# Four LayerNorm squares issued on ScalarE in place of GpSimd, in a two-layer sandwich network on 8 cores

## The chip, the cores and the metric

One Trainium2 chip, all 8 cores. Each core computes two of the 16 sequences (2048 tokens of width 1024) by itself; the cores exchange nothing. The metric is the device time in microseconds of the slowest core. In what follows PE is TensorE, DVE is VectorE, ACT is ScalarE, POOL is GpSimd and SP is SyncE, which issues DMAs.

## The reference

Two layers, each of an attention-like part and a feed-forward part, and each part stands between two LayerNorms (over the 1024 features), the second of them added to the stream:

```python
def _layernorm(x, axis=-1, eps=1e-5):
    m = jnp.mean(x, axis=axis, keepdims=True)
    v = jnp.var(x, axis=axis, keepdims=True)
    return (x - m) / jnp.sqrt(v + eps)
...
    # --- layer 0 (sandwich) ---
    x = x + _layernorm(_L0_attn_ref(_layernorm(x, axis=-1), ...), axis=-1)
    x = x + _layernorm(_L0_ffn_ref(_layernorm(x, axis=-1), ...), axis=-1)
    # --- layer 1 (sandwich) ---
    x = x + _layernorm(_L1_attn_ref(_layernorm(x, axis=-1), ...), axis=-1)
    x = x + _layernorm(_L1_ffn_ref(_layernorm(x, axis=-1), ...), axis=-1)
```

`_L0_attn_ref` is a recurrence over time (RWKV: keys, values and a gate from three 1024x1024 products, a running maximum and two running sums, then an output product). `_L0_ffn_ref` rounds its weights to -1, 0 and 1, multiplies 1024 to 4096, applies gelu, a LayerNorm over the 4096, and multiplies back to 1024. The second layer is causal attention with 16 heads and a product with small gated additions.

## The kernel before

The kernel is one program of four phases, laid one behind the other. Features lie on the partitions, tokens along the free dimension. A small scheduler of its own (`Prog`) records every operation with what it reads and writes. Each engine then runs its operations in the order in which the code recorded them; a wait is placed where an operation reads or overwrites what another engine or a DMA produced or still reads, and an engine's `drain` where it depends on its own earlier operation. So the order on an engine is the order of the text, and an operation that waits holds up all that stands behind it on its engine.

Phase 1 (`emit_phase1`, the recurrence) runs over 16 tiles of 256 tokens. Its steps for a tile are `stA` (load x, cast it to bf16 in `xb`, L415, square it into `sqx`, L417, LayerNorm statistics, apply them, mix with the token before), `stB` (three products), `stCa`, `stCb`, `stCc` (the recurrence, which ends in a multiplication on DVE, L592, and one on POOL, L594, that gives `rw`) and `stD` (output product L606, evacuated to `xb2` by L613, square into the same `sqx`, L616, statistics, apply, and a DMA that adds the result to x1, L627). The order is written out by hand. In the steady state one turn is:

```python
        if i > 0:
            stD(order[i - 1])
        if i + 1 < NTT:
            stB(order[i + 1])
        stCa(ti)
        stCb(ti)
        stCc(ti)
        if i + 2 < NTT:
            stA(order[i + 2])
```

so that the first part of tile i+2 follows the end of the recurrence of tile i, and the output product of tile i comes behind both. `sqx` is one buffer: `stA` writes the shifted tile into it too (L427, L431), and the mixing on POOL and DVE (L449) reads it before L616 may write it again.

The statistics (`emit_ln_stats`) are the same chain everywhere: 8 products with a column of ones sum the tile (L368, in phase 2 L798), 8 more sum the squares (L373, L804), three small DVE operations form mean and variance (L378, L381, L384; L809, L812, L815), ACT takes Ln and Exp (L387, L391; L818, L822), one product spreads both numbers over the partitions (L395, L826), and two ACT copies bring them to SBUF.

Phase 2 (`emit_phase2`) first rounds the weights, then runs over 16 tiles of 256 tokens. `stA2` loads and casts (L848), squares (L850), takes the statistics and applies them. `stF2` is the product to 4096 (L865) with 16 gelu evacuations on ACT (L872). `stH2` squares all of `hb` into `h2b` on POOL (L878, 8192 elements a partition), takes the statistics over 4096 and applies them on DVE (L883, L888, L893). `stC2` is the product back (L907), evacuation (L914), cast (L917), square (L919), statistics, and the result's DMA to x2 (L931). The order of a turn is `stH2(ti)`, `stC2(ti)`, `stF2(ti+1)`, `stA2(ti+2)`, so that L850 of tile ti+2 stands on POOL ahead of L878 of tile ti+1.

Phases 3 and 4 (the second layer) square on ACT already (L1061, L1489, L1497, L1580) and are not touched.

Of the kernel before, what the change touches and what calls it, by code (L numbers as in the profile page):

```python
# [8 lines left out]
AF = mybir.ActivationFunctionType  # L9
# [230 lines left out]
def emit_phase1(nc, P, A, dram, pb):  # L240
# [28 lines left out]
    xb, xbB = A.alloc("p1_xb", 128, EC * TT, BF16)  # L269
    sqx, sqxB = A.alloc("p1_sqx", 128, EC * TT, BF16)  # L270
# [20 lines left out]
    xb2, xb2B = A.alloc("p1_xb2", 128, EC * TT, BF16)  # L291
    xb2C = [P.buf("sbuf", xb2B.start + g * 2 * TT * 2,
                  xb2B.start + (g + 1) * 2 * TT * 2, f"p1_xb2_g{g}") for g in range(4)]
    sqx2, sqx2B = sqx, sqxB
# [16 lines left out]
    for (hb, hbuf), (sb, sbuf) in (((wk_h, wk_b), (wkb, wkbB)),  # L311
# [5 lines left out]
                out=ap3(d, 0, [[EC * 1024, 128], [1024, EC], [1, 1024]]), in_=s),  # L317
# [85 lines left out]
    def stA(ti):  # L403
        tt, s = divmod(ti, BL)
        t0 = tt * TT
        xt, xtB = xin[ti % 2]
        src = x_h.ap()[s].rearrange("(c p) t -> p c t", p=128)[:, :, t0:t0 + TT]
        P.dma("sync", lambda e, d=xt, sr=src: e.dma_start(
                out=ap3(d, 0, [[EC * TT, 128], [TT, EC], [1, TT]]), in_=sr),
              reads=[x_b], writes=[xtB], tag=f"x_ld{ti}")  # L410
        xdst = x1_h.ap()[s].rearrange("(c p) t -> p c t", p=128)[:, :, t0:t0 + TT]
        P.dma("gpsimd", lambda e, xt=xt, d=xdst: e.dma_start(
                out=d, in_=ap3(xt, 0, [[EC * TT, 128], [TT, EC], [1, TT]])),
              reads=[xtB], writes=[x1_subs[s * 8 + t0 // 256]], tag=f"x_cp{ti}")
        P.op("scalar", lambda e, xt=xt: e.copy(out=xb[:, :], in_=xt[:, :]),  # L415
             reads=[xtB], writes=[xbB], tag=f"xb{ti}")
        P.op("gpsimd", lambda e: e.tensor_mul(out=sqx[:, :], in0=xb[:, :], in1=xb[:, :]),  # L417
             reads=[xbB], writes=[sqxB], tag=f"sq{ti}")
        emit_ln_stats(xb, xbB, sqx, sqxB, stat, statB, muB, muBB, rstdB, rstdBB,
                      4, 5, f"ln1_{ti}")  # L420
        P.op("vector", lambda e, xt=xt: e.tensor_tensor(
                out=v3(s1), in0=v3(xt), in1=b3(muB), op=ALU.subtract),
             reads=[xtB, muBB], writes=[s1B], tag=f"lnsub{ti}")
        P.op("vector", lambda e: e.tensor_tensor(
                out=v3(xln), in0=v3(s1), in1=b3(rstdB), op=ALU.mult),
             reads=[s1B, rstdBB], writes=[xlnB], tag=f"lnmul{ti}")
        P.op("scalar", lambda e, s=s: e.copy(  # L427
                out=ap3(sqx, 0, [[EC * TT, 128], [TT, EC], [1, 1]]),
                in_=ap3(carry[("xc", s)], 0, [[EC, 128], [1, EC], [0, 1]])),
             reads=[carryB[("xc", s)]], writes=[sqxB], tag=f"xx0_{ti}")  # L430
        P.op("scalar", lambda e: e.copy(  # L431
                out=ap3(sqx, 1, [[EC * TT, 128], [TT, EC], [1, TT - 1]]),
                in_=ap3(xln, 0, [[EC * TT, 128], [TT, EC], [1, TT - 1]])),
             reads=[xlnB], writes=[sqxB], tag=f"xxs_{ti}")
        P.op("vector", lambda e, s=s: e.tensor_copy(
                out=carry[("xc", s)][:, :],
                in_=ap3(xln, TT - 1, [[EC * TT, 128], [TT, EC]])),
             reads=[xlnB], writes=[carryB[("xc", s)]], tag=f"xcu_{ti}")
        P.op("vector", lambda e: e.tensor_sub(out=s1[:, :], in0=xln[:, :], in1=sqx[:, :]),
             reads=[xlnB, sqxB], writes=[s1B], tag=f"diff{ti}")  # L440
        for (tm, tmB, dst, dstB, nm, eng, sc) in (
                (tmk, tmkB, xkb, xkbB, "k", "vector", s2),
                (tmv, tmvB, xvb, xvbB, "v", "gpsimd", s3),
                (tmr, tmrB, xrb, xrbB, "r", "vector", s2)):
            scB = s2B if sc is s2 else s3B
            P.op(eng, lambda e, tm=tm, sc=sc: e.tensor_tensor(
                    out=v3(sc), in0=v3(s1), in1=cb3(tm), op=ALU.mult),
                 reads=[s1B, tmB], writes=[scB], tag=f"xm{nm}{ti}")
            P.op(eng, lambda e, dst=dst, sc=sc: e.tensor_add(  # L449
                    out=dst[:, :], in0=sc[:, :], in1=sqx[:, :]),  # L450
                 reads=[scB, sqxB], writes=[dstB], tag=f"xa{nm}{ti}")
# [145 lines left out]
    def stD(ti):  # L597
        tt, s = divmod(ti, BL)
        t0 = tt * TT
        xt, xtB = xin[ti % 2]  # L600
        rw_, rwB_ = rwb[ti % 2]
        for cc in range(EC):
            bank = 3
            col = (cc % 2) * TT
            for dc in range(EC):
                P.op("tensor", lambda e, cc=cc, dc=dc, bank=bank, col=col, rw_=rw_: e.matmul(  # L606
                        pb[bank][0][:, col:col + TT],
                        wob[:, dc * 1024 + cc * 128: dc * 1024 + cc * 128 + 128],
                        rw_[:, dc * TT:(dc + 1) * TT],
                        start=(dc == 0), stop=(dc == EC - 1)),  # L610
                     reads=[wobB, rwB_], writes=[pb[bank][1]], tag=f"mmo{ti}_{cc}_{dc}")
            if cc % 2 == 1:
                P.op("scalar", lambda e, cc=cc, bank=bank: e.copy(  # L613
                        out=xb2[:, (cc - 1) * TT:(cc + 1) * TT], in_=pb[bank][0][:, 0:2 * TT]),
                     reads=[pb[bank][1]], writes=[xb2C[cc // 2]], tag=f"evo{ti}_{cc}")
        P.op("gpsimd", lambda e: e.tensor_mul(out=sqx2[:, :], in0=xb2[:, :], in1=xb2[:, :]),  # L616
             reads=[xb2B], writes=[sqx2B], tag=f"aosq{ti}")
        emit_ln_stats(xb2, xb2B, sqx2, sqx2B, stat2, stat2B, muB2, muB2B,
                      rstdB2, rstdB2B, 6, 7, f"ln2_{ti}")
        P.op("vector", lambda e: e.tensor_tensor(  # L620
                out=v3(s1), in0=v3(xb2), in1=b3(muB2), op=ALU.subtract),
             reads=[xb2B, muB2B], writes=[s1B], tag=f"posub{ti}")
        P.op("vector", lambda e: e.tensor_tensor(
                out=v3(s1), in0=v3(s1), in1=b3(rstdB2), op=ALU.mult),
             reads=[s1B, rstdB2B], writes=[s1B], tag=f"pomul{ti}")
        dst = x1_h.ap()[s].rearrange("(c p) t -> p c t", p=128)[:, :, t0:t0 + TT]
        P.dma("gpsimd", lambda e, d=dst: e.dma_start(  # L627
                out=d, in_=ap3(s1, 0, [[EC * TT, 128], [TT, EC], [1, TT]]),
                accum_op=ALU.add),
              reads=[s1B], writes=[x1_subs[s * 8 + t0 // 256]], tag=f"x1_st{ti}")  # L630
# [38 lines left out]
def emit_phase2(nc, P, A, dram, pb):  # L669
# [32 lines left out]
    xb, xbB = A.alloc("p2_xb", 128, EC * TT, BF16)  # L702
    sqx, sqxB = A.alloc("p2_sqx", 128, EC * TT, BF16)
# [136 lines left out]
    def stA2(ti):  # L840
        s, tt = divmod(ti, NT // BL)
        t0 = tt * TT
        xt, xtB = xin[ti % 2]
        src = x1_h.ap()[s].rearrange("(c p) t -> p c t", p=128)[:, :, t0:t0 + TT]
        P.dma("sync", lambda e, d=xt, sr=src: e.dma_start(
                out=ap3(d, 0, [[EC * TT, 128], [TT, EC], [1, TT]]), in_=sr),
              reads=[x1_subs[s * 8 + t0 // 256]], writes=[xtB], tag=f"p2xld{ti}")
        P.op("scalar", lambda e, xt=xt: e.copy(out=xb[:, :], in_=xt[:, :]),  # L848
             reads=[xtB], writes=[xbB], tag=f"p2xb{ti}")
        P.op("gpsimd", lambda e: e.tensor_mul(out=sqx[:, :], in0=xb[:, :], in1=xb[:, :]),  # L850
             reads=[xbB], writes=[sqxB], tag=f"p2sq{ti}")
# [47 lines left out]
    def stC2(ti):  # L899
# [3 lines left out]
        for dc in range(EC):  # L903
# [9 lines left out]
            if dc % 2 == 1:  # L913
                P.op("scalar", lambda e, dc=dc, bank=bank: e.copy(  # L914
                        out=xout[:, (dc - 1) * TT:(dc + 1) * TT], in_=pb[bank][0][:, 0:2 * TT]),
                     reads=[pb[bank][1]], writes=[xoutC[dc // 2]], tag=f"p2pe{ti}_{dc}")
        P.op("scalar", lambda e: e.copy(out=xb[:, :], in_=xout[:, :]),  # L917
             reads=list(xoutC), writes=[xbB], tag=f"p2ob{ti}")
        P.op("gpsimd", lambda e: e.tensor_mul(out=sqx[:, :], in0=xb[:, :], in1=xb[:, :]),  # L919
             reads=[xbB], writes=[sqxB], tag=f"p2osq{ti}")  # L920
        emit_ln_stats(xb, xbB, sqx, sqxB, EC, f"p2l3_{ti}")
        P.op("vector", lambda e: e.tensor_tensor(out=v3(s1, EC), in0=v3(xout, EC),
# [3 lines left out]
                                                 in1=b3(rstdB, EC), op=ALU.mult),  # L926
# [802 lines left out]
```

How the kernel before makes its waits and increments, by code:

```python
        def replay(ename, eng):  # L175
            for (o, needs_drain, ww) in streams[ename]:
                if needs_drain:
                    eng.drain()
                for key, val in ww:
                    eng.wait_ge(sems[key], val)
                ins = o.emit(eng)
                if o.kind == "dma":
                    ins.then_inc(sems[("dma", o.skey)], 16)
                elif o.inc_needed:
                    ins.then_inc(sems[("eng", o.eng)], 1)
            finals = {}
            for o in dma_by_queue[ename]:
                finals[o.skey] = skey_cnt[o.skey]
            for sk, v in finals.items():
                eng.wait_ge(sems[("dma", sk)], v)
```

## Time and profile before

| | us |
|---|---|
| three timed runs | 8810.75, 8950.28, 8979.88 (median 8950.28) |
| the profiled execution, by its own clock | 8790.22 |
| its span on core 2, from the first to the last instruction | 8788.7 |
| spans of the other cores | 8770.3 to 8786.7 |
| busy in the span: PE, DVE, ACT, POOL | 4472.4, 3236.1, 2599.1, 1437.0 |

Phase 1 fills the span to about 2345 us, phase 2 (the rounding of the weights first, its tiles from about 2730) to about 4985, phases 3 and 4 the rest. The busy times are sums over the whole span, and no engine is busy for more than 51% of it; the time is set by chains of operations on different engines. The profile and all rows are those of core 2, the slowest.

### The profile page before, as it was taken

Reading aid. Unit: us, or ns where it says so; the run is one execution under the profiler, and the core shown is the slowest. Engines: PE = TensorE matmul, PEld = TensorE weight load, DVE = VectorE, ACT = ScalarE, POOL = GpSimd, SP = SyncE. Lnnn points to the kernel's source line nnn. Section 1 sums busy time; section 2 is a strip of 40 time slices with the busy share of each in tenths; the row PEclk is TensorE's granted clock in tenths of the full one; section 3 lists DMA queues with packets and bytes.
Section 4 is the critical chain, followed back from the end, with each engine's and each line's share of the span. In section 5 each row is a group of like instructions: output and inputs, shape, how many; then the busy total and the mean of one; then the engine's idle time right before and its main releaser. Section 6 shows DMA issues by size and latency. Waiting matters only on the chain.

```text
span 8788.7 us, 63212 instructions; the slowest of 8 cores (8770.3 to 8788.7 us)
## 1 busy us (share of the span) xinstructions
PE 4472.4 (51%) x20980; PEld 2239.5 (25%) x21044; DVE 3236.1 (37%) x3110; ACT 2599.1 (30%) x3532; POOL 1437.0 (16%) x822
## 2 busy tenths in 40 slices
PE   0433423423212666666565578356575745556575
PEld 0322212212101544444354333011121211111121
DVE  0555555555334343443434233322303042331303
ACT  0222222222242111111111122245353524435353
POOL 0333333333200111111111100011010101001010
PEclk9656656666655777777777788566666665666666
DMA  9100111100231000000000221301000011101000
GB/s 129 29 24 20 29 24 20 29 19 15 71 119 59 20 10 20 10 20 20 10 20 10 67 91 59 93 18 43 27 17 28 16 53 29 33 11 39 28 15 11
DMA packets 136329, 308.63 MB, mean 35 GB/s; under 512 B 9488, under 2 KB 66832, under 8 KB 133456
## 3 DMA queue, kind: packets, MB, share of 16 engines
q0 software_dynamic: 48160, 128.23, 6.9%
q1 hardware_dynamic: 87856, 176.37, 6.7%
q8 instruction: 180, 2.95, 0.1%
q14 instruction: 133, 1.09, 0.0%
HBM read 247.98 MB, written 109.18 MB: 41 GB/s over the span
## 4 chain that ended last, share of the span: by engine, by line
PE 41%; DVE 26%; ACT 14%; issue 6%; POOL 5%; DMA 2%; another core or an unknown queue 2%; DVEq 2%; POOLq 1%; ACTq 1%; SPq 0%
PE pb L865 6%; PE pb L1418 5%; PE pb L907 5%; PE pb L466 4%; PE pb L1397 4%; ACT p_ptb L1404 3%; DVE p_stat L812 2%; DVE p_s L888 2%; DVE p_s L883 2%; DVEq L178 2%; PE pb L1559 1%; PE pb L1478 1%; DVE p_hb L893 1%; PE pb L1077 1%
## 5 line engine op out<-in xcount | busy, mean ns | idle before, releaser
L1397 PE MATMUL pb<-p_qa,p_khw 65*128 65x512 bf16 x1280 | 615.6, 535 | 391.2 <-ACT p_ptb L1404 380.3
L1404 ACT ACTIVATE p_ptb<-pb 128x512 bf16<-128x512 f32 x1280 | 696.7, 593 | 358.2 <-PE pb L1397 314.1
L907 PE MATMUL pb<-p_hb,p_wpq 128*128 128x256 bf16 x4096 | 586.8, 295 | 332.8 <-DVE p_hb L893 332.8
L1408 POOL TENSOR_SCALAR_AFFINE_SELECT p_ptb<-p_ptb 128x512 bf16<-128x512 bf16 x512 | 302.8, 614 | 1758.3 <-ACT p_ptb L1404 1755.8
L1418 PE MATMUL pb<-p_ptb,p_vse 128*65 128x512 bf16 x1280 | 568.3, 593 | 26.5 <-POOL p_ptb L1408 26.1
L1441 DVE TENSOR_SCALAR p_rbc<-p_rbc 64x512 f32<-64x512 f32 x128 | 53.6, 419 | 1369.2 <-ACT p_rbc L1437 1369.2
L907 PEld LDWEIGHTS pb<-p_hb,p_wpq 128*128 128x128 bf16 x4096 | 417.0, 102 | 511.7 <-issue 455.9
L368 PE MATMUL pb<-p_xb,p_onesc 128*1 128x256 bf16 x256 | 45.7, 339 | 888.3 <-ACT p_xb L415 875.2
L865 PE MATMUL pb<-p_xln,p_wfq 128*128 128x256 bf16 x4096 | 486.1, 285 | 5.5 <-DVE p_xln L856 5.5
L809 DVE TENSOR_SCALAR p_stat<-pb 1x512 f32<-1x512 f32 x48 | 32.6, 679 | 1144.0 <-PE pb L804 1144.0
L865 PEld LDWEIGHTS pb<-p_xln,p_wfq 128*128 128x128 bf16 x4096 | 417.2, 102 | 94.1 <-issue 29.9
L1397 PEld LDWEIGHTS pb<-p_qa,p_khw 65*128 65x128 bf16 x1280 | 124.5, 105 | 870.2 <-issue 863.8
L606 PE MATMUL pb<-p_rw,p_wo 128*128 128x256 bf16 x1024 | 184.6, 357 | 229.1 <-POOL p_rw L594 137.5
L914 ACT COPY p_xout<-pb 128x512 f32<-128x512 f32 x64 | 37.5, 586 | 881.1 <-PE pb L907 881.1
L1418 PEld LDWEIGHTS pb<-p_ptb,p_vse 128*65 128x65 bf16 x1280 | 207.0, 162 | 324.0 <-issue 318.5
L919 POOL TENSOR_TENSOR p_sqx<-p_xb 128x2048 bf16<-128x2048 bf16 x16 | 57.6, 3600 | 1252.6 <-ACT p_xb L917 1173.6
L368 PEld LDWEIGHTS pb<-p_xb,p_onesc 128*1 128x1 bf16 x256 | 23.7, 98 | 906.6 <-issue 896.2
L826 PE MATMUL pb<-p_stat,p_onesr 1*128 1x512 f32 x96 | 83.1, 959 | 331.7 <-ACT p_stat L822 331.7
L872 ACT ACTIVATE p_hb<-pb 128x512 bf16<-128x512 f32 x256 | 152.9, 597 | 265.0 <-PE pb L865 264.8
L373 PE MATMUL pb<-p_sqx,p_onesc 128*1 128x256 bf16 x256 | 58.8, 409 | 330.3 <-POOL p_sqx L417 177.9
L878 POOL TENSOR_TENSOR p_h2b<-p_hb 128x8192 bf16<-128x8192 bf16 x16 | 221.3, 13831 | 22.1 <-PE pb L798 22.1
L606 PEld LDWEIGHTS pb<-p_rw,p_wo 128*128 128x128 bf16 x1024 | 123.3, 125 | 308.7 <-issue 270.6
(282 smaller groups left out, 8658.2 us busy)
## 6 DMA issues: line engine op xcount, KB each, us to landing
p_khw<-kh SPq DMA_DIRECT2D x160, 256.0 KB, 3.5
p_xin<-x SPq DMA_DIRECT2D x32, 1024.0 KB, 5.4
x<-p_xin POOLq DMA_DIRECT2D x32, 1024.0 KB, 5.1
x<-p_s POOLq DMA_DIRECT2D x16, 1024.0 KB, 10.0
p_qstg<-WfcT SPq DMA_DIRECT2D x8, 2048.0 KB, 8.1
p_qstg<-WprT SPq DMA_DIRECT2D x32, 512.0 KB, 3.7
p_xin<-x SPq DMA_DIRECT2D x8, 2048.0 KB, 7.9
p_x2t<-x SPq DMA_DIRECT2D x8, 2048.0 KB, 8.6
```

What stands on the lines that cost most here:

```text
L178: eng.drain()
L466: e.matmul(pb[bank][0][:, col:col + TT], wt[:, ec * 1024 + dc * 128: ec * 1024 + dc * 128 + 128], src_t[:, ec * TT:(ec + 1) * TT], start=( ...
L606: P.op("tensor", lambda e, cc=cc, dc=dc, bank=bank, col=col, rw_=rw_: e.matmul(pb[bank][0][:, col:col + TT], wob[:, dc * 1024 + cc * 128: ...
L812: P.op("vector", lambda e: e.tensor_mul(out=stat[0:1, 2 * TT:3 * TT], in0=stat[0:1, 0:TT], in1=stat[0:1, 0:TT]), reads=[statB], writes=[st ...
L865: P.op("tensor", lambda e, hc=hc, ec=ec, bank=bank, col=col: e.matmul(pb[bank][0][:, col:col + TT], wfq[:, ec * HFF + hc * 128: ec * HFF + ...
L878: P.op("gpsimd", lambda e: e.tensor_mul(out=h2b[:, :], in0=hb[:, :], in1=hb[:, :]), reads=list(hbC), writes=[h2bB], tag=f"p2hsq{ti}")
L883: P.op("vector", lambda e, off=off: e.tensor_tensor(out=v3(s1, EC), in0=ap3(hb, off, [[HC * TT, 128], [TT, 8], [1, TT]]), in1=b3(muB, EC), ...
L907: P.op("tensor", lambda e, dc=dc, hc=hc, bank=bank, col=col: e.matmul(pb[bank][0][:, col:col + TT], wpq[:, hc * D + dc * 128: hc * D + dc ...
L1397: P.op("tensor", lambda e, h=h, km=km, kb=kb, bank=bank: e.matmul(pb[bank][0][:, 0:QB], kb[0:65, km * 128: km * 128 + 128], qa[0:65, h * Q ...
L1404: P.op("scalar", lambda e, pt=pt, bank=bank: e.activation(out=pt[:, :], in_=pb[bank][0][:, 0:QB], func=AF.Exp), reads=[pb[bank][1]], write ...
L1408: P.op("gpsimd", lambda e, pt=pt, km=km, qb=qb: e.affine_select(out=pt[:, :], in_=pt[:, :], pattern=[[1, QB]], compare_op=ALU.is_ge, fill=0.0,
L1418: P.op("tensor", lambda e, h=h, km=km, pt=pt, nk=nk128, ob=ob: e.matmul(ob[0][0:65, 0:QB], vse[:, (km * H + h) * 65: (km * H + h) * 65 + 6 ...
```

## The change

In four places the square of a 128x2048 bf16 tile is issued on ACT as an activation with the function Square instead of on POOL as a multiplication of the tile with itself. Inputs, outputs and what is recorded as read and written stay the same. L878 stays on POOL.

```diff
-        P.op("gpsimd", lambda e: e.tensor_mul(out=sqx[:, :], in0=xb[:, :], in1=xb[:, :]),
+        P.op("scalar", lambda e: e.activation(out=sqx[:, :], in_=xb[:, :], func=AF.Square),
              reads=[xbB], writes=[sqxB], tag=f"sq{ti}")
...
-        P.op("gpsimd", lambda e: e.tensor_mul(out=sqx2[:, :], in0=xb2[:, :], in1=xb2[:, :]),
+        P.op("scalar", lambda e: e.activation(out=sqx2[:, :], in_=xb2[:, :], func=AF.Square),
              reads=[xb2B], writes=[sqx2B], tag=f"aosq{ti}")
...
-        P.op("gpsimd", lambda e: e.tensor_mul(out=sqx[:, :], in0=xb[:, :], in1=xb[:, :]),
+        P.op("scalar", lambda e: e.activation(out=sqx[:, :], in_=xb[:, :], func=AF.Square),
              reads=[xbB], writes=[sqxB], tag=f"p2sq{ti}")
...
-        P.op("gpsimd", lambda e: e.tensor_mul(out=sqx[:, :], in0=xb[:, :], in1=xb[:, :]),
+        P.op("scalar", lambda e: e.activation(out=sqx[:, :], in_=xb[:, :], func=AF.Square),
              reads=[xbB], writes=[sqxB], tag=f"p2osq{ti}")
```

The four are L417 and L616 in phase 1, L850 and L919 in phase 2, 16 times each. The rows on PE and DVE keep their order. On POOL, one turn of phase 1 (L594 is `rw`, L412 the DMA that copies x to x1, L446 and L449 the mixing of the next tile, L627 the DMA that adds to x1):

```order
 L594 TENSOR_TENSOR p_rw_72<-p_s_69,p_sr_64 128x2048
 L412 DMA x<-p_xin_52 128x8x256
-L417 TENSOR_TENSOR p_sqx<-p_xb 128x2048
-L446 TENSOR_TENSOR p_s_71<-p_s_69,p_tmv 128x2048
-L449 TENSOR_TENSOR p_xv<-p_s_71,p_sqx 128x2048
-L616 TENSOR_TENSOR p_sqx<-p_xb_74 128x2048
+L446 TENSOR_TENSOR p_s_71<-p_s_69,p_tmv 128x2048
+L449 TENSOR_TENSOR p_xv<-p_s_71,p_sqx 128x2048
 L627 DMA x<-p_s_69 128x8x256
 L526 TENSOR_TENSOR p_s_71<-p_s_70,p_v_63 128x2048
```

Both squares are gone from POOL; L417 had stood behind `rw` and the DMA. On ACT in the same phase (L583 is the last exponential of the recurrence, L415 the cast of x, L613 the four evacuations of the output product, L387 and L391 the Ln and Exp of the statistics):

```order
 L583 ACTIVATE p_s_71<-p_s_71 128x2048
 L415 CAST p_xb<-p_xin_52 128x2048
+L417 ACTIVATE p_sqx<-p_xb 128x2048
 L387 ACTIVATE p_stat<-p_stat,p_lnc 1x256
 L391 ACTIVATE p_stat<-p_stat,p_lnc 1x256
@@ -35,4 +38,5 @@
 L431 COPY p_sqx<-p_xln 128x8x255
 L613 CAST p_xb_74<-pb 128x512 x4
+L616 ACTIVATE p_sqx<-p_xb_74 128x2048
 L387 ACTIVATE p_stat<-p_stat,p_lnc 1x256
 L391 ACTIVATE p_stat<-p_stat,p_lnc 1x256
```

Each square now follows the cast or evacuation that makes its input, on the same engine. On POOL in phase 2 (L931 is the result's DMA of one tile and then of the next, L878 the square of `hb`):

```order
 L931 DMA x<-p_xin_107 128x8x256
-L850 TENSOR_TENSOR p_sqx<-p_xb 128x2048
-L878 TENSOR_TENSOR p_h2b<-p_hb 128x8192
-L919 TENSOR_TENSOR p_sqx<-p_xb 128x2048
+L878 TENSOR_TENSOR p_h2b<-p_hb 128x8192
 L931 DMA x<-p_xin_108 128x8x256
```

L878 has nothing ahead of it now but the DMA of the tile before.

## Rows read from the trace of the kernel before

**Rows 1.** The page's chain that ended last, shares by engine.

```profile
PE 41%; DVE 26%; ACT 14%; issue 6%; POOL 5%; DMA 2%; another core or an unknown queue 2%; DVEq 2%; POOLq 1%; ACTq 1%; SPq 0%
```

**Rows 2.** Waits of PE: who waited for whom, us in total, times, longest.

```profile
PE pb L373 <- POOL p_sqx L417: 177.9, 16, 12.7
PE pb L373 <- POOL p_sqx L616: 152.4, 16, 11.3
...
PE pb L804 <- POOL p_sqx L919: 44.6, 16, 3.1
PE pb L804 <- POOL p_sqx L850: 41.9, 16, 2.8
```

**Rows 3.** Timeline, phase 1, around L417 (start, duration, instruction, idle before).

```profile
1013.50 1.88 ACT L415 CAST p_xb<-p_xin 128x2048 bf16<-128x2048 f32 x1
...
1018.61 2.29 DVE L592 TENSOR_TENSOR p_s<-p_s,p_s 128x2048 f32<-128x2048 f32 x1 [4.82 <-POOL p_s L590]
1021.04 4.05 POOL L594 TENSOR_TENSOR p_rw<-p_s,p_sr 128x2048 bf16<-128x2048 f32 x1 [2.61 <-DVE p_s L592]
...
1025.99 3.62 POOL L417 TENSOR_TENSOR p_sqx<-p_xb 128x2048 bf16<-128x2048 bf16 x1
...
1031.73 0.68 DVE L378 TENSOR_SCALAR p_stat<-pb 1x512 f32<-1x512 f32 x1 [10.83 <-PE pb L373]
...
1032.99 0.41 DVE L384 TENSOR_TENSOR p_stat<-p_stat 1x256 f32<-1x256 f32 x1
```

**Rows 4.** Timeline, phase 1, the same turn around L616.

```profile
1046.80 5.70 POOL L446 TENSOR_TENSOR p_s<-p_s,p_tmv 128x2048 f32<-128x2048 f32 x1 [17.19 <-DVE p_s L439]
...
1049.12 5.52 DVE L449 TENSOR_TENSOR p_xk<-p_s,p_sqx 128x2048 bf16<-128x2048 f32 x1
...
1060.80 2.29 DVE L449 TENSOR_TENSOR p_xr<-p_s,p_sqx 128x2048 bf16<-128x2048 f32 x1
1063.23 3.60 POOL L616 TENSOR_TENSOR p_sqx<-p_xb 128x2048 bf16<-128x2048 bf16 x1 [4.67 <-DVE p_xr L449]
```

**Rows 5.** Timeline, phase 2, from the last gelu to the Ln of the statistics.

```profile
2922.18 0.60 ACT L872 ACTIVATE p_hb<-pb 128x512 bf16<-128x512 f32 x1 [1.15 <-PE pb L865]
...
2924.78 3.60 POOL L850 TENSOR_TENSOR p_sqx<-p_xb 128x2048 bf16<-128x2048 bf16 x1 [23.77 <-ACT p_xb L848]
...
2928.34 13.83 POOL L878 TENSOR_TENSOR p_h2b<-p_hb 128x8192 bf16<-128x8192 bf16 x1
...
2931.26 11.19 DVE L812 TENSOR_TENSOR p_stat<-p_stat 1x256 f32<-1x256 f32 x1
2942.52 0.41 DVE L815 TENSOR_TENSOR p_stat<-p_stat 1x256 f32<-1x256 f32 x1
```

**Rows 6.** Timeline, phase 2, around L919.

```profile
3018.79 1.90 ACT L917 CAST p_xb<-p_xout 128x2048 bf16<-128x2048 f32 x1
...
3020.83 1.03 PE L798 MATMUL pb<-p_xb,p_onesc 128*1 128x256 bf16 x8 [2.80 <-ACT p_xb L917]
3020.89 3.60 POOL L919 TENSOR_TENSOR p_sqx<-p_xb 128x2048 bf16<-128x2048 bf16 x1 [78.72 <-ACT p_xb L917]
...
3024.63 1.87 PE L804 MATMUL pb<-p_sqx,p_onesc 128*1 128x256 bf16 x8 [2.77 <-POOL p_sqx L919]
```

**Rows 7.** Timeline of ACT, phase 3: a cast and a Square behind it.

```profile
5304.64 3.61 ACT L1059 CAST p_xb<-p_xin 128x4096 bf16<-128x4096 f32 x1
5308.33 3.62 ACT L1061 ACTIVATE p_sqx<-p_xb 128x4096 bf16<-128x4096 bf16 x1
```

**Rows 8.** Groups of ACT by form: Squares of L1364, table loads (busy, mean ns, idle before).

```profile
L1364 ACT ACTIVATE p_qsq<-p_qa 64x2048 bf16<-64x2048 bf16 x32 | 61.1, 1910 | 3.2
...
L818 ACT ACT_TABLE_LOAD x16 | 20.5, 1283 | 298.3 <-DVE p_stat L815 298.3
...
L1380 ACT ACT_TABLE_LOAD x8 | 10.3, 1283 | 91.4 <-DVE p_qa L1375 91.4
```

**Rows 9.** Cores: span and mean granted TensorE clock.

```profile
core 2: 8788.7 us, clock 0.673
```

## The prediction

> **What bounds the kernel now.** I read the chain of work that ended last first [rows 1]: PE has 41% of it, DVE 26%, ACT 14% and POOL only 5%, so no engine is full and POOL looks unimportant. Then the waits of PE [rows 2]: the second half of the statistics, the products that sum the squares, waits for exactly the four squares of the change, 16 times each, 177.9 + 152.4 + 44.6 + 41.9 = 416.8 us. That is not the gain, since part of each wait would remain whatever makes the square. So I read the timeline of one turn of each phase, asking for each square what is ready before it and what is late behind it.
>
> In phase 1 [rows 3] the cast L415 is done at 1015.38, but L417 begins at 1025.99: POOL runs in order, and it first has to wait for the end of the recurrence (L592 on DVE, done 1020.90) and run L594 (to 1025.09) and issue a DMA. The square is 10.6 us late for a reason that has nothing to do with it, and the statistics and all that follows (the output product stands behind them on PE) wait. At L616 [rows 4] the case is different: its input has long been there, but it may not write sqx before the last reader, L449 on DVE, is done at 1063.09. Here the wait stays, and only the length of the square can change. In phase 2 [rows 5] L850 waits for the cast and then stands ahead of L878, the long square of hb, whose input was complete at 2922.78. L878 starts at 2928.34. At L919 [rows 6] nothing else is queued; the square follows the cast and PE waits for it.
>
> **The cost of a Square on ACT.** No row shows a 128x2048 Square. A 128x4096 one takes 3.62 [rows 7] and a 64x2048 one 1.91 [rows 8], so one of 128x2048 lies between 1.81 (half of the first) and 1.91; I take 1.91, the same free length. Between cast and Square on the same engine there is a gap of 5308.33 - 5308.25 = 0.08 [rows 7]. The Square is followed by PE after about 0.11, as L798 follows L917 (3020.69 to 3020.83, of which some is PE's own start) [rows 6]. On ACT the new instruction holds up nothing: behind it stand only the Ln and Exp of the same statistics, and the evacuations that come later are of products that PE issues behind these statistics anyway.
>
> **L417, 14 steady turns.** The Square runs 1015.46 to 1017.37; L368 is on PE until about 17.4, and L373 to about 19.4 (8 such products take 1.87 at the most, as L804 does [rows 6]). The next statistics operation on DVE, L378, stands behind L592 and starts at 1020.98, not at 1031.73 [rows 3]. It ends at 21.66. Now L381, a small operation with both inputs in SBUF, meets L594 on POOL, 1021.04 to 1025.09. The row to go by is L812 [rows 5]: it starts inside L878 and takes 11.19 us, to 2942.45, 0.28 behind the end of L878 (2942.17), where the same shape without POOL beside it takes 0.41, as L384 and L815 do [rows 3, 5]. L449 likewise takes 5.52 beside L446 and 2.29 alone [rows 4]. So L381 is held to 1025.09 + 0.28 = 1025.37, and L384 ends at 25.86 instead of 33.40: 7.54 us a turn. If L381 were not held it would end near 22.16 and L384 near 22.65, 3.2 us more. These are the two ends; the row says held. The output product's input rw is ready at 1025.09, before either. 14 x 7.54 = 105.6 us. What is late next is the recurrence itself, which sets L592.
>
> The Trainium skill has this as a rule (SBUF — State Buffer, Who interferes with whom): DVE and GpSimd share a port pair that is locked for a whole instruction, and a DVE instruction with two SBUF inputs waits for a GpSimd instruction that reads SBUF. By that rule the trace agrees, with 11.19 us for an operation of 0.41. With the rule the sum is the 247 us below, without it 292; it speaks against a part of what the change could bring, since the work that it sets free on DVE meets POOL's own.
>
> **L417, the first two tiles.** Only the length counts: on POOL 3.60 + 0.14 before it + 0.12 behind, on ACT 1.91 + 0.10 + 0.11, so 1.7 us each, 3.4 together.
>
> **L616, 16 times.** Start at 1063.2 as before, end at 65.1 in place of 66.83: 1.7 us, 27.2 together. The new wait of ACT is for L449 on DVE; what it covers on ACT is idle.
>
> **L850, 15 times** (in the last turn no L850 is ahead of L878). L878 starts 0.2 behind the last gelu (L919 starts 0.2 behind L917 [rows 6]), at 2922.98 in place of 2928.34: 5.36 us. All behind it moves along, because L812 ends with L878 and only then come L815, the Ln, and PE's products over hb and h2b. 15 x 5.36 = 80.4. The Square itself (to about 2926.6), L804 and L809 lie under L878, which now ends at 2936.8; if that cover were gone they would still be 1.7 us shorter than now. The first L850 (tile 0) gives 1.8.
>
> **L919, 16 times.** From the end of the cast to L804: 3.94 now (3020.69 to 24.63), 0.08 + 1.91 + 0.14 = 2.13 then: 1.8, 28.8 together. PE's idle time between L798 and L804 shrinks from 2.77 to 1.0 us. L798 runs at 1.03 and L804 at 1.87 for the same 8 products, so PE had fallen from its upper level (2.4 GHz) to its lower (1.2) between them; with the shorter gap L804 may still be fast. That is worth from 0 to 16 x 0.84 = 13 us, and as much again if the product behind it keeps the level. I take 0.
>
> **Sum.** 105.6 + 3.4 + 27.2 + 80.4 + 1.8 + 28.8 = 247 us. Phases 3 and 4 do not change. The profiled execution of 8790.2 becomes 8543. The timed runs shown lie 20.5 (lowest), 160 (median) and 190 us above the profiled execution; I put the prediction 20 above my sum, at 8563.
>
> **Rivals.**
>
> *A, L381 is not held by L594.* 14 x 3.2 = 45 us more gain, 8518. For it: L381 is issued only 0.7 us behind the start of L594, and the rows show the hold with other POOL instructions. Against: L446 is of the same kind as L594 and holds L449 [rows 4].
>
> *B, only the length counts.* If something else sets the end of each stretch, the queue position of L417 and L850 is worth nothing, and 64 squares give 1.75 each, 112 us: 8563 + 135 = 8698. For it: POOL has 5% of the chain [rows 1], and the gain of a change to an engine off the chain is often taken by the next chain. Against: between L592 and L378 DVE is idle for 10.83 us and waits through PE for L417 alone [rows 2, 3]; in phase 2 DVE waits inside L812 for L878 alone [rows 5].
>
> *C, Square needs a table load of its own.* A load takes 1.283 us [rows 8]. If Square could not run from the tables of Ln and Exp, each L616 and L919 would pay one before itself and one before Ln (32 x 2.57 = 82), each of 14 L417 one before its Ln (18; its own is hidden) and the first two both (5): 105 us back, 8668. For it: after gelu and Sigmoid other tables are in. Against: L1061 follows a cast and precedes Ln, and L1364 stands 32 times between the square roots of L1380, which load tables only 8 times [rows 8], once a block; so both sets hold Square.
>
> The Trainium skill (ScalarE: Activation LUTs, Table sets) says that cheap functions are in every set, naming relu, copy, identity and abs but not Square, and puts a switch at 2.66 us with its drain. By that price C would give back 218 us in place of 105, and an estimate from the page comes out at 8781; the table-load rows of this trace carry 1.283.
>
> *D, PE's clock falls.* The mean granted clock is 0.673 [rows 9]. PE holds 41% of the chain, 3600 us. If fewer pauses led to a lower mean, PE's part would grow with 0.673 over the new clock. At 0.60 that is 3600 x 0.122 = 438 us, more than the 247 gained: 8563 + 438 = 9001, slower. From 0.63 on the gain is used up. Against: in rows 6 the lower level follows idle time of PE, and the change takes idle time away.
>
> **How the numbers follow.** Forecast 0.76, A 0.08, B 0.07, C 0.06, D 0.03. About 2% is what a measurement of this kernel can tell from no change. From the profiled 8790.2 that is 176 us: the forecast (2.8%, or 2.6% with the 20 us on top) and A are beyond it, B (1.3% after subtracting 112) and C (142 us, 1.6%) within, D beyond it on the slow side. So faster 0.84, same 0.13, slower 0.03. The low end of the range is A without the 20 us (8498) and with 28 for a PE that stays fast, 8470; the high end is my sum with the spread of the timed runs, 8543 + 190 = 8733, which takes in B and C.
>
> **What would show it.** The timeline of after should have L373 of the steady turns at the heels of L368, L381 at about 3.6 us beside L594 (0.41 under A), L384 ending about 5 us behind L592 instead of 12.5; turns of phase 1 shorter by 9.2 and of phase 2 by 7.2 us; L878 starting 0.2 behind the last gelu; L616 still waiting for L449; the number of table loads unchanged (more under C); Squares of 1.9 us. It is wrong if turns shrink by 3.5 us only (B) or if the mean clock falls (D).

## The result and the profile after

| | kernel before | changed kernel |
|---|---|---|
| timed runs, median (lowest to highest), 10 each | 8949.21 (8787.24 to 9081.59) | 8673.59 (8546.71 to 8765.09) |
| timed again with experiment e9, 11 and 6 runs | 8889.05 (8787.37 to 8945.61) | 8638.64 (8570.57 to 8673.45) |
| profiled execution | 8790.22 | 8546.71 |
| span of core 2 | 8788.7 | 8543.8 |

The ratio is 0.979 with a 95% interval from 0.969 to 0.988 in the first comparison, and 0.973 from 0.966 to 0.980 in the second. Both leave out runs in which the cores of one die were disturbed, which is why neither ratio is that of the medians. The profiled executions differ by 243.5 us (2.8%; the sum on record said 247). So the gain is estimated at 2.1 and 2.7%. The first interval reaches from 1.2 to 3.1%, the second from 2.0 to 3.4%: the kernel is faster, but that it is faster by over 2% isn't shown beyond doubt.

The chain that ended last has lost two points of POOL and gained one each of PE and ACT, against [rows 1]. Page of the changed kernel (its slowest core is core 5):

```profile
PE 42%; DVE 26%; ACT 15%; issue 6%; POOL 3%; DVEq 2%; DMA 2%; another core or an unknown queue 2%; ACTq 1%; POOLq 1%; SPq 0%
```

The waits of PE in the changed kernel, core 5 (us in total, times, longest), those that answer to [rows 2] and the one that grew:

```profile
PE pb L395 <- ACT p_stat L391: 174.1, 32, 8.3
...
PE pb L373 <- ACT p_sqx L616: 110.3, 16, 7.9
```

The wait for L417 is gone from the list (177.9 before). That for L616 fell from 152.4 to 110.3 and no more. A wait has grown that was 104.5 before: L395, the product that spreads the statistics, now waits for them while L594 runs. The timeline of one turn of phase 1 on core 5 (start, duration, instruction, idle before) shows how, against [rows 3]:

```profile
961.53 1.88 ACT L415 CAST p_xb<-p_xin 128x2048 bf16<-128x2048 f32 x1
...
963.49 1.91 ACT L417 ACTIVATE p_sqx<-p_xb 128x2048 bf16<-128x2048 bf16 x1
963.55 1.86 PE L368 MATMUL pb<-p_xb,p_onesc 128*1 128x256 bf16 x8 [49.58 <-ACT p_xb L415]
965.54 1.87 PE L373 MATMUL pb<-p_sqx,p_onesc 128*1 128x256 bf16 x8
966.64 2.29 DVE L592 TENSOR_TENSOR p_s<-p_s,p_s 128x2048 f32<-128x2048 f32 x1 [4.82 <-POOL p_s L590]
968.85 0.67 DVE L378 TENSOR_SCALAR p_stat<-pb 1x512 f32<-1x512 f32 x1
969.08 4.05 POOL L594 TENSOR_TENSOR p_rw<-p_s,p_sr 128x2048 bf16<-128x2048 f32 x1 [2.61 <-DVE p_s L592]
969.61 3.79 DVE L381 TENSOR_TENSOR p_stat<-p_stat 1x256 f32<-1x256 f32 x1
...
973.48 0.41 DVE L384 TENSOR_TENSOR p_stat<-p_stat 1x256 f32<-1x256 f32 x1
```

L373 follows L368 at once and is done 1.4 us before DVE is free. L384 ends at 973.89, 4.96 behind the end of L592 (968.93), where it was 12.50: 7.54 us gained. L381 takes 3.79 us, to 0.27 behind the end of L594. The same turn at the second square, against [rows 4]:

```profile
1001.29 2.29 DVE L449 TENSOR_TENSOR p_xr<-p_s,p_sqx 128x2048 bf16<-128x2048 f32 x1
1003.73 1.91 ACT L616 ACTIVATE p_sqx<-p_xb 128x2048 bf16<-128x2048 bf16 x1 [6.99 <-DVE p_xr L449]
1005.78 1.87 PE L373 MATMUL pb<-p_sqx,p_onesc 128*1 128x256 bf16 x8 [7.87 <-ACT p_sqx L616]
```

It still waits for the last reader of sqx. Phase 2 of the changed kernel, same view, against [rows 5, 6]:

```profile
2730.94 1.90 ACT L917 CAST p_xb<-p_xout 128x2048 bf16<-128x2048 f32 x1
2732.92 1.91 ACT L919 ACTIVATE p_sqx<-p_xb 128x2048 bf16<-128x2048 bf16 x1
...
2734.97 1.87 PE L804 MATMUL pb<-p_sqx,p_onesc 128*1 128x256 bf16 x8 [0.96 <-ACT p_sqx L919]
...
2772.85 13.83 POOL L878 TENSOR_TENSOR p_h2b<-p_hb 128x8192 bf16<-128x8192 bf16 x1 [21.66 <-ACT p_hb L872]
2774.50 1.91 ACT L850 ACTIVATE p_sqx<-p_xb 128x2048 bf16<-128x2048 bf16 x1
...
2779.30 7.65 DVE L812 TENSOR_TENSOR p_stat<-p_stat 1x256 f32<-1x256 f32 x1
```

L878 now starts ahead of L850, and L812 waits for it 7.65 us in place of 11.19. L804 starts 4.03 us behind the start of the cast L917, which is 4.03 - 1.90 = 2.13 behind its end. The table loads (instructions that bring another set of functions into ACT) are as many as before in every group; that of L818 in the changed kernel, core 2:

```profile
L818 ACT ACT_TABLE_LOAD x16 | 20.5, 1283 | 190.0 <-DVE p_stat L815 190.0
```

**Where the 245 us of core 2 lie.** The first and last start of L594 and of L917 cut the span into pieces. For the changed kernel:

```profile
L594 POOL TENSOR_TENSOR p_rw<-p_s,p_sr x16: 4053/4054/4055, 353.8 to 2173.1; 128x2048 bf16<-128x2048 f32 x16
```

```profile
L917 ACT CAST p_xb<-p_xout x16: 1897/1897/1898, 2729.4 to 4720.1; 128x2048 bf16<-128x2048 f32 x16
```

and for the kernel before:

```profile
L594 POOL TENSOR_TENSOR p_rw<-p_s,p_sr x16: 4055/4056/4057, 353.5 to 2309.8; 128x2048 bf16<-128x2048 f32 x16
```

```profile
L917 ACT CAST p_xb<-p_xout x16: 1897/1899/1900, 2879.0 to 4965.1; 128x2048 bf16<-128x2048 f32 x16
```

| piece | before | after | gain | the prediction's terms there |
|---|---|---|---|---|
| start to first L594 | 353.5 | 353.8 | -0.3 | 3.4 |
| first to last L594 (phase 1) | 1956.3 | 1819.3 | 137.0 | 14 x 7.54 + 15 x 1.7 = 131 |
| last L594 to first L917 | 569.2 | 556.3 | 12.9 | 1.7 + 1.8 + 5.4 = 9 |
| first to last L917 (phase 2) | 2086.1 | 1990.7 | 95.4 | 14 x 5.36 + 15 x 1.8 = 102 |
| last L917 to the end | 3823.6 | 3823.7 | -0.1 | 1.8 |

Of the 137.0 us of phase 1 some 7 belong to core 2 of the kernel before, whose first two turns took 134.7 and 134.9 us; on the other cores the same piece shrank by 129.0 to 135.3 us. So the match with 131 is good to a few us and no better.

### The profile page after: what moved, and what is told of

Its sections match the earlier page's. It is cut to its first block, busy times and chain, and to the rows that moved or that the text cites. A ratio compares the mean times of both kernels' runs of the same rounds, so it can differ in the third digit from the quotient of the medians.

```text
span 8545.1 us, 63269 instructions; the slowest of 8 cores (8520.2 to 8545.1 us)
## 1 busy us (share of the span) xinstructions
PE 4479.9 (52%) x21044; PEld 2237.2 (26%) x21044; DVE 3229.4 (38%) x3110; ACT 2718.5 (32%) x3596; POOL 1204.1 (14%) x758
## 3 DMA queue, kind: packets, MB, share of 16 engines
q14 instruction: 132, 1.08, 0.0%
## 4 chain that ended last, share of the span: by engine, by line
PE 42%; DVE 26%; ACT 15%; issue 6%; POOL 3%; DVEq 2%; DMA 2%; another core or an unknown queue 2%; ACTq 1%; POOLq 1%; SPq 0%
PE pb L1418 6%; PE pb L907 5%; PE pb L865 5%; PE pb L466 4%; PE pb L1397 4%; ACT p_ptb L1404 3%; DVEq L178 2%; DVE p_s L888 2%; DVE p_s L883 2%; PE pb L1559 2%; PE pb L1478 2%; DVE p_stat L812 1%; PE pb L1077 1%; DVE p_hb L893 1%
## 5 line engine op out<-in xcount | busy, mean ns | idle before, releaser
L907 PE MATMUL pb<-p_hb,p_wpq 128*128 128x256 bf16 x4096 | 588.6, 295 | 333.2 <-DVE p_hb L893 333.2
L907 PEld LDWEIGHTS pb<-p_hb,p_wpq 128*128 128x128 bf16 x4096 | 417.8, 102 | 514.3 <-issue 457.5
L368 PE MATMUL pb<-p_xb,p_onesc 128*1 128x256 bf16 x256 | 45.5, 338 | 889.4 <-ACT p_xb L415 876.3
L878 POOL TENSOR_TENSOR p_h2b<-p_hb 128x8192 bf16<-128x8192 bf16 x16 | 221.3, 13834 | 760.5 <-ACT p_hb L872 738.3
L368 PEld LDWEIGHTS pb<-p_xb,p_onesc 128*1 128x1 bf16 x256 | 23.6, 98 | 907.8 <-issue 897.4
L931 POOL DMA_DIRECT2D x<-p_xin x16 | 14.7, 917 | 1538.4 <-DVE p_xin L928 1448.2
L826 PE MATMUL pb<-p_stat,p_onesr 1*128 1x512 f32 x96 | 84.1, 970 | 279.5 <-ACT p_stat L822 279.5
L1259 PE MATMUL pb<-p_xb,p_onesc 128*1 128x512 bf16 x192 | 84.3, 618 | 215.0 <-ACT p_xb L1495 137.1
```

The costliest lines, as they stand in the source:

```text
L878: P.op("gpsimd", lambda e: e.tensor_mul(out=h2b[:, :], in0=hb[:, :], in1=hb[:, :]), reads=list(hbC), writes=[h2bB], tag=f"p2hsq{ti}")
L907: P.op("tensor", lambda e, dc=dc, hc=hc, bank=bank, col=col: e.matmul(pb[bank][0][:, col:col + TT], wpq[:, hc * D + dc * 128: hc * D + dc ...
```

## The experiments

The lines below are of one profiled execution of each kernel. In several of these executions the mean clock of all cores was lower than the 0.673 of the profile before, and the spans were longer (e2: 0.658 to 0.670, 8782.6 to 8876.5 us where 27 us less than before was expected). So the terms are read from the pieces above and from the distance between two starts of the same line in neighbouring turns, its median over the 15 distances of a phase, on the core named. In every kernel but e2 and e10 at least four cores, the one named among them, agree with it to 14 us in both phases. Two starts of L917 in the kernel before, 139.95 us apart:

```profile
3298.66 1.90 ACT L917 CAST p_xb<-p_xout 128x2048 bf16<-128x2048 f32 x1
...
3438.61 1.90 ACT L917 CAST p_xb<-p_xout 128x2048 bf16<-128x2048 f32 x1
```

| kernel (core) | L594 first to last | median turn, phase 1 | L917 first to last | median turn, phase 2 |
|---|---|---|---|---|
| before (0) | 1948.6 | 132.1 | 2086.2 | 139.9 |
| changed (2) | 1819.3 | 122.8 | 1990.7 | 133.1 |
| e1 only L417 (2) | 1844.7 | 124.5 | 2086.2 | 139.9 |
| e2 only L616 (6) | 1918.8 | 129.7 | 2101.0 | 139.9 |
| e3 only L850 (0) | 1953.2 | 132.1 | 2038.5 | 136.5 |
| e4 only L919 (4) | 1949.8 | 132.1 | 2086.1 | 139.9 |
| e5 late (3) | 1887.7 | 127.4 | 2038.3 | 136.5 |
| e6 twice, bare (4) | 1848.0 | 125.1 | 2038.7 | 136.5 |
| e7 twice, covered (2) | 1819.9 | 122.8 | 1990.6 | 133.1 |
| e8 one SBUF input (2) | 1772.5 | 119.4 | 1895.3 | 126.3 |
| e10 e8's edit on before (2) | 1953.0 | 132.1 | 2000.7 | 132.2 |
| e11 half more (3) | 1818.4 | 122.9 | 2038.4 | 136.5 |
| e12 two more (2) | 1818.5 | 122.9 | 2055.4 | 136.7 |

**e1 to e4, one square at a time.** Each is the kernel before with one of the four edits of the diff.

> The kernel before with only the first square of phase 1 (L417) on ACT. Theory (its place in POOL's queue is what costs): the 14 steady turns end L384 7.5 us earlier, and the first two tiles 1.7, so the profiled execution is 109 us below that of before; L381 takes about 3.6 us in those 14 turns, because it then meets L594. Rival (only the length of the square counts): 16 x 1.75 = 28 us below, and L381 stays at 0.41.

Phase 1 became 1948.6 - 1844.7 = 104 us shorter and phase 2 stayed. The shortest span of a core fell from 8770.3 to 8660.5, 110 us. L381 meets L594 (times are minimum, median and maximum in ns):

```profile
L381 DVE TENSOR_TENSOR p_stat<-p_stat x32: 411/414/3796, 182.3 to 2224.9; 1x256 f32<-1x256 f32 x32
```

That is the theory's 109, with the held L381 that the rival excludes; the rival's 28 falls.

> The kernel before with only the second square of phase 1 (L616) on ACT. Its input is not what it waits for, but the last reader of sqx (L449 on DVE), so only its length can be gained: 16 x 1.7 = 27 us below the profiled execution of before. If ACT's queue (evacuations behind the waiting square) cost something, less than 27 or a loss.

Not settled by itself: phase 1 was 30 us shorter on cores 6 and 7, 2 to 10 on cores 0 to 3, longer on 4 and 5, at a lower clock on all of them. e6 tests the same term by making it longer.

> The kernel before with only the first square of phase 2 (L850) on ACT. Theory (it stands ahead of the long square L878): L878 starts 0.2 us behind the last gelu in place of 5.6, 15 x 5.4 + 1.8 = 82 us below the profiled execution of before. Rival (only the length counts): 16 x 1.75 = 28 us.

Phase 2 became 47.7 us shorter, 3.4 a turn where 5.4 were expected. L878 did start directly behind the last gelu. More than the rival's 28, less than the theory's 75 for this piece (82 in all): the place counts, but 2 us a turn are missing. The trace of e3 (core 0) has them in two groups of products of `stH2`, which stand between L878 and the next product L907:

```profile
3338.91 6.29 PE L798 MATMUL pb<-p_hb,p_onesc 128*1 128x256 bf16 x32
...
3351.81 2.04 PE L826 MATMUL pb<-p_stat,p_onesr 1*128 1x512 f32 x2 [3.11 <-ACT p_stat L822]
```

In the kernel before these take 5.34 and 1.09, as the lines under e4 show: 0.95 and 0.95 us longer.

> The kernel before with only the second square of phase 2 (L919) on ACT. Nothing is queued around it and PE waits for it, so theory and rival agree: 16 x 1.8 = 29 us below the profiled execution of before; up to 13 to 28 more if PE keeps its upper clock level over the shorter gap (L804 at 1.03 us for 8 products in place of 1.87).

Nothing: turns of 139.9 as before, though the Square did its part. Here both theory and rival are wrong, and the trace shows where the 1.8 us went. The end of a turn in e4, core 4, which is shorter by 1.8 up to L826:

```profile
3429.50 1.90 ACT L917 CAST p_xb<-p_xout 128x2048 bf16<-128x2048 f32 x1
3431.48 1.91 ACT L919 ACTIVATE p_sqx<-p_xb 128x2048 bf16<-128x2048 bf16 x1
...
3433.53 1.87 PE L804 MATMUL pb<-p_sqx,p_onesc 128*1 128x256 bf16 x8 [0.96 <-ACT p_sqx L919]
```

and the products of `stH2` in the middle of the turn, in the kernel before (core 2):

```profile
3367.29 5.34 PE L798 MATMUL pb<-p_hb,p_onesc 128*1 128x256 bf16 x32
...
3379.24 1.09 PE L826 MATMUL pb<-p_stat,p_onesr 1*128 1x512 f32 x2 [3.11 <-ACT p_stat L822]
```

and in e4 (core 4):

```profile
3356.38 6.21 PE L798 MATMUL pb<-p_hb,p_onesc 128*1 128x256 bf16 x32
...
3369.20 2.04 PE L826 MATMUL pb<-p_stat,p_onesr 1*128 1x512 f32 x2 [3.12 <-ACT p_stat L822]
```

The same products take 0.87 and 0.95 us longer, 1.82 together: what L919 had gained. The granted clock of these stretches says why. Windows of the kernel before and of e4 (start and end, length, busy and count of PE, weight loads, DVE, ACT, POOL, then the clock, DMA share, GB/s):

```profile
3367.00:3373.00 6.00, 6.00 (x38) 3.78 (x38) 4.59 (x2) 0.65 (x2) 0.00 (x0) 0.69 0.01 3
3378.00:3381.00 3.00, 1.09 (x2) 0.29 (x2) 0.11 (x1) 1.59 (x4) 0.00 (x0) 1.00 0.00 0
```

```profile
3356.00:3363.00 7.00, 7.00 (x39) 4.19 (x39) 4.58 (x2) 0.65 (x2) 0.00 (x0) 0.60 0.01 2
3368.00:3372.00 4.00, 2.04 (x2) 0.50 (x2) 0.19 (x1) 1.62 (x4) 0.00 (x0) 0.56 0.00 0
```

L826 ran at 2.4 GHz before (granted clock 1.00) and at 1.2 GHz in e4 (0.50 over its own 2.04 us), though the idle time ahead of it is the same 3.1 us.

**e5, the squares on ACT, but late.** Two added waits put them back where POOL's queue had had them.

```diff
         P.op("scalar", lambda e: e.activation(out=sqx[:, :], in_=xb[:, :], func=AF.Square),
-             reads=[xbB], writes=[sqxB], tag=f"sq{ti}")
+             reads=[xbB] + ([rwb[ti % 2][1]] if ti >= 2 else []), writes=[sqxB], tag=f"sq{ti}")
...
         P.op("gpsimd", lambda e: e.tensor_mul(out=h2b[:, :], in0=hb[:, :], in1=hb[:, :]),
-             reads=list(hbC), writes=[h2bB], tag=f"p2hsq{ti}")
+             reads=list(hbC) + [sqxB], writes=[h2bB], tag=f"p2hsq{ti}")
```

> The changed kernel, all four squares still on ACT, but put back behind what they had stood behind on POOL: L417 also waits for L594, and L878 also waits for L850. Theory (place counts): in 14 steady turns of phase 1 the square starts 0.1 us behind the end of L594, L384 ends 5.0 us later than in the changed kernel (70 us), and in 15 turns of phase 2 L878 starts 3.8 us later (57 us): 127 us above the profiled execution of the changed kernel, about 8674. Rival (only the length counts): within 10 us of the changed kernel.

Phase 1 took 1887.7 - 1819.3 = 68 us more (70 expected), phase 2 47.6 more (53 for this piece). Its shortest span, 8683.3, is 140 above the changed kernel's core 2 where 127 were expected; its mean clock was 0.665 to 0.673. The square is as fast as in the changed kernel and half of the gain is gone, so the moment at which the queue lets it start is worth as much as the rest. Timeline of e5, core 3:

```profile
995.66 4.05 POOL L594 TENSOR_TENSOR p_rw<-p_s,p_sr 128x2048 bf16<-128x2048 f32 x1 [2.61 <-DVE p_s L592]
999.81 1.91 ACT L417 ACTIVATE p_sqx<-p_xb 128x2048 bf16<-128x2048 bf16 x1 [9.80 <-POOL p_rw L594]
...
1004.61 0.41 DVE L381 TENSOR_TENSOR p_stat<-p_stat 1x256 f32<-1x256 f32 x1
```

L381 runs in 0.41 when it comes behind L594.

**e6 and e7, a second Square behind the first.**

```diff
         P.op("scalar", lambda e: e.activation(out=sqx2[:, :], in_=xb2[:, :], func=AF.Square),
              reads=[xb2B], writes=[sqx2B], tag=f"aosq{ti}")
+        P.op("scalar", lambda e: e.activation(out=sqx2[:, :], in_=xb2[:, :], func=AF.Square),
+             reads=[xb2B], writes=[sqx2B], tag=f"daosq{ti}")
```

and the same for L919 in e6; for L417 and L850 in e7.

> The changed kernel with L616 and L919 each issued twice in a row (the second writes the same values again). Both lie bare on the path, so each second Square of 1.91 us plus 0.08 between them should be seen in full: 32 x 2.0 = 64 us above the profiled execution of the changed kernel.

Phase 1: 28.7 us more for 15 second squares of 2.0, as expected, so a microsecond saved at L616 is worth a microsecond. Phase 2: 48 us more in place of 30, turns of 136.5 in place of 135.1 (e11 and e12 take this up).

> The changed kernel with L417 and L850 each issued twice in a row. Theory: L850 lies under L878 (L812 is held to its end), so its second Square costs nothing; L417 has 1.4 us between the end of L373 and the start of L378, and L381 is held to the end of L594, so a second Square of 2.0 delays only L378, which L381's hold takes up: 0. The first two tiles pay 2 us each. Together 4 us above the profiled execution of the changed kernel. If neither is covered: 32 x 2.0 = 64 us.

Phase 1 and phase 2 are unchanged to 0.6 us, and the first L594 starts at 357.5 in place of 353.8, the 4 us of the two first tiles. Timeline of e7, core 2 (L419 is the second Square, L814 the former L812):

```profile
967.43 1.91 ACT L419 ACTIVATE p_sqx<-p_xb 128x2048 bf16<-128x2048 bf16 x1
...
972.23 3.14 DVE L381 TENSOR_TENSOR p_stat<-p_stat 1x256 f32<-1x256 f32 x1
```

L378 is 0.6 us later and L381's hold 0.65 shorter (3.14 for 3.79). The hold works as a cover.

**e8 and e10, statistics that read one operand from PSUM.** The same edit is made in phase 2.

```diff
-        P.op("vector", lambda e: e.tensor_mul(out=st_[0:1, 2 * TT:3 * TT],
-                                              in0=st_[0:1, 0:TT], in1=st_[0:1, 0:TT]),
-             reads=[stB_], writes=[stB_], tag=f"{tag}_musq")
+        P.op("vector", lambda e: e.scalar_tensor_tensor(
+                out=st_[0:1, 2 * TT:3 * TT], in0=pb[bsum][0][0:1, 0:TT], scalar=1.0 / n,
+                in1=st_[0:1, 0:TT], op0=ALU.mult, op1=ALU.mult),
+             reads=[stB_, pb[bsum][1]], writes=[stB_], tag=f"{tag}_musq")
...
+                out=st_[0:1, 2 * TT:3 * TT], in0=pb[bsum][0][0:1, TT:2 * TT], scalar=1.0 / n,
+                in1=st_[0:1, 2 * TT:3 * TT], op0=ALU.mult, op1=ALU.subtract),
```

> The changed kernel with L381 and L384, L812 and L815 written so that each reads one operand from PSUM (the sum times 1/n) and one from SBUF; the formula is the same. Theory (a DVE operation with two SBUF inputs is held until the POOL instruction beside it ends): L381 and L812 fall to about 0.4 us. Phase 1: L384 ends 3.2 us earlier in 14 turns, 45 us. Phase 2: the first statistics are then done under L878, with the Ln, Exp and the 32 sums over hb, and the 32 products over h2b follow the end of L878 directly: 6 to 7 us in 15 turns, 100 us. Together 145 us below the profiled execution of the changed kernel, about 8400, and 4.4% below before. Rival (POOL holds any DVE operation, or these small ones for another reason): same time as the changed kernel, within 10 us, and L812 still near 7.7 us.

Against the changed kernel phase 1 is 46.8 us shorter (45) and phase 2 95.4 (100). The ratio to the kernel before is 0.964, from 0.957 to 0.972, median 8495.87 of 4 runs: the fastest version of this study. The former L381 and L812 beside POOL, e8, core 2, timeline of phase 1 and all of L814:

```profile
951.81 4.05 POOL L596 TENSOR_TENSOR p_rw<-p_s,p_sr 128x2048 bf16<-128x2048 f32 x1 [2.61 <-DVE p_s L594]
952.35 0.41 DVE L381 SCALAR_TENSOR_TENSOR p_stat<-pb,p_stat 1x256 f32<-1x256 f32 x1
```

```profile
L814 DVE SCALAR_TENSOR_TENSOR p_stat<-pb,p_stat x48: 410/412/414, 2554.4 to 4581.1; 1x256 f32<-1x256 f32 x48
```

No one of them is above 0.414 us, in the middle of the same POOL instructions. So POOL does not hold every DVE operation, and these small ones run free once one of their two operands comes from PSUM. The edit also changes the instruction (`scalar_tensor_tensor` for `tensor_mul` and `tensor_sub`), and no run separates the two. A single SBUF input is not enough by itself either. In the same turn of e8 L583, a `tensor_scalar` with one SBUF input, takes 2.90 us and ends 1.08 behind the POOL instruction L590, where L579, of the same kind and shape and started ahead of L590, takes 1.23:

```profile
936.12 1.23 DVE L579 TENSOR_SCALAR p_s<-p_s 128x2048 f32<-128x2048 f32 x1
936.47 4.80 POOL L590 TENSOR_TENSOR p_s<-p_s,p_v 128x2048 f32<-128x2048 f32 x1 [2.91 <-DVE p_s L577]
...
939.45 2.90 DVE L583 TENSOR_SCALAR p_s<-p_s 128x2048 f32<-128x2048 f32 x1 [2.11 <-ACT p_s L581]
```

By the Trainium skill ("SBUF — State Buffer", "Who interferes with whom") a DVE operation with two SBUF inputs waits for a running POOL instruction that reads SBUF, and one with at most one SBUF input doesn't, unless it runs in one of the modes that use both ports, which a `tensor_scalar` can enter. The rows of L381 and L812 agree with both halves, and L583 fits the exception, though no row shows its mode.

> The kernel before, squares on POOL, with only the edit of e8 to the statistics. In phase 1 L381 does not meet a POOL instruction in the kernel before, so turns stay at 132.1 us. In phase 2 L812 no longer waits for L878: 6 to 7 us in 15 turns, turns of 133.1 in place of 139.9 and about 100 us below the kernel before. If the hold costs nothing there, no difference.

Phase 1 as before on core 2; phase 2 is 85.5 us shorter there and 64 to 119 on the other cores. Seven of the 15 turns on core 2 took 129.7 us, less than the 133.1 expected, and others up to 141. So the hold cost the kernel before as well; how much is not settled by turns that scatter so.

**e9, the changed kernel again.**

> The changed kernel again, timed in 5 rounds beside the kernel before. By the two profiled executions (8790.2 and 8546.7) the ratio is 0.972. The first ratio was 0.979 with an interval from 0.969 to 0.988. Theory (the sum was right and the spread of the timed runs blurs it): a ratio of 0.972 within 0.007. Rival (the gain is really smaller in the timed runs, because PE's clock takes part of it): 0.979 or above again.

0.973, interval 0.966 to 0.980. It fits the theory's 0.972 and holds the rival's 0.979 only at its edge. The rival, a really smaller gain in the timed runs, is not excluded. The pieces repeat: on core 2 of e9 phase 1 takes 1819.2 us and phase 2 1990.6, against 1819.3 and 1990.7.

**e11 and e12, how phase 2 answers to a known delay.** Behind L919 stands half a second Square (`sqx[:, 0:1024]` from `xb[:, 0:1024]`) in e11, two whole ones in e12.

> The changed kernel with half a second Square (128x1024, 1.06 us and 0.08 before it) behind L919, bare on the path of phase 2. If durations add up, turns of phase 2 grow by 1.1 us, from 133.1 to 134.2. If the clock of PE gives and takes in steps, as e3, e4 and e6 suggest, they stay at 133.1 or jump to 136.5.

> The changed kernel with L919 issued three times, 4.0 us more on the bare path of phase 2. If durations add up: turns of 137.1 us. In steps: 136.5, the same as e6 had with only 2.0 us more (or 139.9).

With 1.1 us more the turn grew by 3.4 and with 2.0 (e6) by 3.4, so short delays do not simply add up. With 4.0 most turns grew by 3.3 to 3.7 and four of the 15 by 6.4 to 6.8. Over the phase this is 64.7 us, 4.3 a turn, so that in the mean of e12 the durations nearly add up; the steps show in the single turns only. In e11, core 3, most of the 2.3 us beyond the added 1.1 is again in the products of `stH2`, which in the changed kernel (core 5) take 5.56 and 1.09, 1.8 us less together:

```profile
2924.22 6.41 PE L798 MATMUL pb<-p_hb,p_onesc 128*1 128x256 bf16 x32
...
2937.23 2.04 PE L826 MATMUL pb<-p_stat,p_onesr 1*128 1x512 f32 x2 [3.12 <-ACT p_stat L822]
```

## Why the prediction was right and where it was wrong

The sum of the terms came out right and the number put on record was not: 8563 is 111 us below the measured median, and as a gain against the median before, 4.3%, it is twice the measured 2.1%. The step that failed is the last one, "I put the prediction 20 above my sum". The median of the timed runs lies 127 us above the profiled execution for the changed kernel and 159 for the kernel before. A second step, at L919, was wrong in its mechanism, but the sum hides it. Both are taken up below, after the terms.

**L417, 7.54 a turn.** Right, to the hundredth in the turn shown, and by itself in e1 (104 for the 105.6 of these turns, 7.6 a turn). The held L381 was read correctly from L812's row; rival A is refuted by e1 and by the changed kernel, and e8 shows what A would have been worth, 46.8 us.

**L417, the first two tiles, 3.4.** The squares were shorter, but the first cast began at 177.0 in place of 175.5, since x arrived later, and nothing was left of it in the profile; e7 shows the tiles lie bare on the path.

**L616, 1.7 each.** Right: the wait for L449 stayed, and e6 got 28.7 us for 15 squares. Alone (e2) it could not be read.

**L850, 5.36 a turn, and L919, 1.8.** The mechanism was right in each row: L878 starts behind the last gelu, L804 starts 2.13 behind the cast. Together they were 7.2 a turn and gave 6.8. Taken alone they gave 3.4 and 0. The step that failed in the mechanism is the one at L919, "That is worth from 0 to 16 x 0.84 = 13 us, and as much again if the product behind it keeps the level. I take 0." I let PE's clock only help, and only at the next product. It moved elsewhere in the turn, and against the gain: L798 over hb and L826 slower by 1.82 us in e4 and by 1.90 in e3. The bound had to reach below nothing, by the whole 29 us. That the sum for both came out within 7 us is in part luck of where the turn landed: in the changed kernel L826 kept its 1.09 us and L798 took 5.56.

**Rivals.** B (only the length) is refuted by e5 and e7. C: no added table load, after gelu and Sigmoid too. D (the mean clock falls) did not come: in the profiled executions that of core 2 rose from 0.673 to 0.678. But a local form of D is what took L919's gain in e4.

**From the sum to the number on record.** The sum, 8543, met the profiled execution of 8546.7 within 4 us. The step "I put the prediction 20 above my sum" failed: it gives 20 us to a distance that was 8673.59 - 8546.71 = 127 us. The timed runs lie up to 218 us above the changed kernel's profile. I had seen such a spread in three runs of before (20.5, 160 and 190) and used only its lowest. Against the median before of 8949 my 8563 even reads as a gain of 4.3%, and nothing in the working supports more than 2.8%; the ratios measured are 2.1 and 2.7%. The gain should have been stated as a ratio and put on the median, 8950 x 0.972 = 8699. "Faster by over 2%" at 0.84 was too sure for a forecast of 2.8% where one comparison of ten runs each has an interval of one per cent to each side. The range, to 8733, held the median.

## What to carry to other kernels

An instruction on an engine with 16% load can be the one that matters, if it stands in order behind something late or ahead of something long: read what was ready before it and what its queue made of it, not its duration. Behind such a wait look for the next one; here it was a small DVE operation held by the POOL instruction beside it, and taking one of its operands from PSUM shortened the span of core 2 by another 151 us (8543.8 to 8392.9). In a loop whose PE goes back and forth between its clock levels a small saving may give nothing (1.8 us in e4) and a small delay may cost three times its size (1.1 us in e11), so test it in the whole loop. And put a gain that was read from profiles on the median of the timed runs as a ratio.

## What was not expected of the hardware

The median turn of phase 2 was 139.9, 136.5, 133.1 or 126.3 us in eleven of the thirteen kernels of the table, and e10 has seven turns of 129.7 on core 2: 3.4 apart each time, though the work that was added or taken away was not. (In e8 single turns go from 125.7 to 126.9; e12, at 136.7, mixes turns of 136.5 and 139.6.) Delays of 1.1 and 2.0 us led to the same turn, and a gain of 1.8 to none. The same phase 2 as in the kernel before took turns of 143.3, one more step, on cores 0 to 3 of e2, at a mean clock of 0.658 to 0.661.

The trace shows the means: the granted clock of PE changes its level at other places of the turn, and the products there take up or give back the difference. It also shows where. From the end of L826 over hb to the next L917 six turns each of the kernel before, the changed kernel, e3 to e7 and e11 took 58.2 to 58.6 us, so their turns differ only in what lies ahead of that point. What decides at which product the level changes wasn't tried. Phase 1 shows little of it: its median turns followed the added and removed times to within 0.5 us, except in e2 (2.4 us gained for 1.7 expected).
